# A load moved to another DMA queue, and three pieces of work moved within their chunks, in a chunked gated delta rule

**Profiler page.** The page is one execution under the profiler, slowest core; times in us unless marked ns, Lnnn a source line. Parts: engine busy times, 40 slices in busy tenths (PEclk is TensorE's granted clock), DMA queues, the critical chain, the costliest instruction groups (busy, mean ns, idle before and its releaser), DMA issues. The chain is left out here.

```text
span 3290.1 us, 51641 instructions
## 1 busy us (share of the span) xinstructions
PE 2764.6 (84%) x18582; PEld 1937.1 (59%) x18590; DVE 1925.4 (59%) x3979; ACT 1350.8 (41%) x2539; POOL 1440.9 (44%) x3255
## 2 busy tenths in 40 slices
PE   5677584678899989899999899999989989988497
PEld 2444262356666666666666666666666666666243
DVE  5455444455666666666666666666666666664413
ACT  4233132244444544444444445444444444542111
POOL 0110030355555555555555555555655565554100
PEclk9788796789888999999999999999989998999799
DMA  1110000333332333333333323333233333231000
GB/s 47 34 33 22 27 1 19 49 67 56 61 62 53 58 52 69 59 63 52 69 58 67 63 52 59 55 73 55 62 54 69 57 68 59 52 69 26 27 0 26
DMA packets 377461, 165.00 MB, mean 50 GB/s; under 512 B 278016, under 2 KB 360832, under 8 KB 376704
## 3 DMA queue, kind: packets, MB, share of 16 engines
q1 hardware_dynamic: 377216, 161.80, 26.2%
HBM read 134.75 MB, written 19.66 MB: 47 GB/s over the span
## 5 line engine op out<-in xcount | busy, mean ns | idle before, releaser
L1138 PE MATMUL psum<-x,d_w 128*128 128x512 f32 x1024 | 499.2, 612 | 43.1 <-DVE d_cv L1538 23.3
L1091 POOL TENSOR_TENSOR d_inv<-d_inv,d_prod 128x126 f32<-128x126 f32 (+22 forms) x992 | 364.4, 367 | 77.7
L1087 POOL TENSOR_TENSOR d_prod<-d_inv,d_blk 128x126 f32<-128x126 f32 (+22 forms) x992 | 349.3, 352 | 109.4 <-DMA d_blk<-blocks 34.2
L1399 ACT ACTIVATE d_Und<-psum,d_sc 128x128 f32<-128x128 f32 x448 | 139.8, 364 | 489.8 <-PE psum L1188 489.8
L1138 PEld LDWEIGHTS psum<-x,d_w 128*128 128x128 f32 x1024 | 188.1, 196 | 198.3 <-issue 146.5
L1147 PE MATMUL psum<-d_wz,x 128*128 128x256 f32 x1024 | 271.3, 388 | 0.0
L1582 DVE SCALAR_TENSOR_TENSOR d_rest<-psum,d_mine,d_V 128x128 f32<-128x128 f32 x448 | 135.6, 344 | 210.3 <-PE psum L1246 210.3
L1538 DVE SCALAR_TENSOR_TENSOR d_cv<-psum,d_taps,d_cv 128x1023 f32<-128x1023 f32 (+2 forms) x192 | 243.3, 1267 | 20.1 <-ACT d_cv L1407 18.8
L1594 DVE SCALAR_TENSOR_TENSOR d_S<-d_S,d_mine,psum 128x128 f32<-128x128 f32 x384 | 116.4, 345 | 235.0 <-PE psum L1202 234.0
L1178 PE MATMUL psum<-d_yq,d_wo 128*128 128x512 f32 x520 | 250.8, 616 | 0.8 <-ACT d_yq L1385 0.8
L1188 PE MATMUL psum<-d_rest,d_TT 128*128 128x128 f32 x896 | 160.9, 305 | 59.9 <-DVE d_rest L1582 59.9
(11 more groups left out here) (295 smaller groups left out, 6239.7 us busy)
## 6 DMA issues: line engine op xcount, KB each, us to landing
d_G<-rows SPq DMA_DIRECT2D x32, 1024.0 KB, 13.9
d_qe<-rows SPq DMA_DIRECT2D x32, 1024.0 KB, 12.8
d_blk<-blocks SPq DMA_DIRECT2D x64, 256.0 KB, 4.0
d_w<-in_w_heads SPq DMA_DIRECT2D x17, 512.0 KB, 3.7
d_inv<-seed SPq DMA_DIRECT2D x32, 256.0 KB, 2.6
blocks<-d_E SPq DMA_DIRECT2D x128, 64.0 KB, 2.1
solved<-d_inv SPq DMA_DIRECT2D x64, 128.0 KB, 7.4
d_TTc<-solved SPq DMA_DIRECT2D x128, 64.0 KB, 2.3
```

The lines of the kernel that those rows point to most:

```text
L1087: pool.tensor_tensor(prod, T[:, 0:m, j:j + 1].to_broadcast([P, m, w]), mid(A[:, j, j + 1:], m), ALU.mult).then_inc(solve_step, 1)
L1091: pool.tensor_tensor(T[:, 0:m, j + 1:], T[:, 0:m, j + 1:], prod, ALU.add).then_inc(solve_step, 1)
L1138: mm = pe.matmul(wide[:, j * W:(j + 1) * W], t.w[:, kt, w * P:(w + 1) * P], x[:, kt, b * L + j * W:b * L + (j + 1) * W], start=kt == 0, st ...
L1399: ins = act.activation(t.Und[:, c % 2, r * P:(r + 1) * P], banks[3][:, r * P:(r + 1) * P], ACT.Copy, scale=sc(b)[:, 2, c, r:r + 1])
```

**Timings so far.**

| what | value |
|---|---|
| median of 3 runs | 3322.95 us (3311.07 to 3324.41) |
| profiled execution, its own time | 3291.86 us |
| its span | 3290.1 us |
| TensorE busy | 2764.6 us (84%) |
| VectorE busy | 1925.4 us (59%) |
| ScalarE busy | 1350.8 us (41%) |
| GpSimd busy | 1440.9 us (44%) |
| mean granted TensorE clock | 0.897 of full |
| load of the decay rows G, 1024 KB, issue to landing | 13.9 us (median) |
| store of the solved blocks, 128 KB, issue to landing | 7.4 us (median) |
| store of the unsolved blocks, 64 KB, issue to landing | 2.1 us (median) |
| reload of the solved blocks, 64 KB, issue to landing | 2.3 us (median) |

**Reference program.**

```python
mixed = silu(causal_conv(hidden @ W_qkv, taps=4))        # q, k: 16 heads x 128; v: 32 heads x 128
q, k = l2norm(q), l2norm(k)
decay = exp((gj[..., :, None] - gj[..., None, :]) * tril) * tril      # per chunk, gj = cumsum(g)
attn = -((k * beta) @ k.T * decay)                       # strictly lower
attn = inverse by forward substitution                   # per chunk, a triangular solve
for j in chunks:                                         # sequential state S
    v_new = attn @ v_beta - (attn @ (k_beta * exp(g))) @ S
    out_j = exp(g) * q @ S + (q @ k.T * decay) @ v_new
    S = S * exp(g_last) + k_decayed.T @ v_new
y = rmsnorm(out * silu(hidden @ W_z)) @ W_out
```

**Change tried.** The load of G is taken from SyncE's list and issued by ScalarE in chunk 4, behind the squares of the keys, which stand ahead of `begin(2)` now and stood behind the gate of chunk 5 before. Of the two turns of the keys (`kt0`, `kt1`) and their copies, both in chunk 5, the first goes to the end of chunk 4. The last tap of the key's convolution, `tap(0, 3)`, goes from the end of chunk 1 to behind `take_keys(2)`; the other taps keep their places.

```diff
@@ -906,7 +906,7 @@
         names = (only(scan, "z0") + only(follow, "g1") + only(scan, "z1")
                  + only(follow, "vt0", "vt1") + only(scan, "z2") + only(follow, "vt2", "vt3") + only(scan, "z3")
                  + only(follow, "nq") + only(past, "pyt0", "pyt1") + only(scan, "z4") + only(past, "po0", "po1")
-                 + only(scan, "z5") + only(conv, "nk") + only(follow, "kt0", "kt1") + only(scan, "z6", "z7")
+                 + only(scan, "z5") + only(follow, "kt0") + only(conv, "nk") + only(follow, "kt1") + only(scan, "z6", "z7")
                  + only(follow, "x32") + only(scan, "yt0", "yt1") + only(follow, "y32") + only(scan, "o0", "o1"))
         base = before.uses if before else 0
         self.at = {n: base + i for i, n in enumerate(names)}
@@ -991,12 +991,6 @@
                     if past:
                         sp.wait_ge(spare_ready, at["po1"] + 1)
                     sp.dma_start(t.wo[:, :, :], row(a.w_out, h).rearrange("o p k f -> p (o k) f")).then_inc(wo_in, 16)
-                if conv:
-                    if follow:
-                        sp.wait_ge(PT_ready, z["PT_ready"] + 2)
-                    sp.dma_start(t.G[:, :, :, :].rearrange("p c r l -> p c (r l)"),
-                                 a.rows[0, b, :, bass.ds(R * hc, R), :].rearrange("c r l -> c (r l)").partition_broadcast(P)
-                                 ).then_inc(rows_in, 16)
                 if follow:
                     sp.wait_ge(solve_step, z["solve_step"] + STEPS)
                     for e in range(2):
@@ -1286,8 +1280,7 @@
                     if past and c == 3:
                         turn_y("pyt1", 1, 1)
                     if follow and c == 5:
-                        for i in range(2):
-                            turn(f"kt{i}", [cut(key(o), 4 * i + j) for j in range(4)])
+                        turn("kt1", [cut(key(o), 4 + j) for j in range(4)])
                     if scan:
                         if c < NC - 1:
                             state(c)
@@ -1296,6 +1289,8 @@
                             gate(c + 1)
                     if follow and c == 1:
                         turn_v(2)
+                    if follow and c == 4:
+                        turn("kt0", [cut(key(o), j) for j in range(4)])
                     if conv and c == 2:
                         piece(1, 2)
                         piece(1, 3)
@@ -1400,6 +1395,12 @@
                                                  scale=sc(b)[:, 2, c, r:r + 1])
                         ins.then_inc(decayed, 1)
                     act.activation(t.Un[:, c % 2, :], pair(banks[3]), ACT.Copy).then_inc(news_moved, 1)
+
+                def move_k(i):
+
+                    act.wait_ge(spare_ready, at[f"kt{i}"] + 1)
+                    act.activation(K(o)[:, 4 * i:4 * i + 4, :].rearrange("p c a -> p (c a)"), spare(f"kt{i}")[:, :],
+                                   ACT.Copy).then_inc(given(f"kt{i}"), 1)
 
                 def begin(s):
 
@@ -1447,6 +1448,16 @@
                         act.wait_ge(silu_done, z["silu_done"] + 1)
                         act.activation(t.yq[:, :], t.cq[:, :], ACT.Square).then_inc(q_squared, 1)
                     if conv and c == 4:
+                        if past:
+                            act.wait_ge(spare_ready, at["po1"] + 1)
+                        if follow:
+                            act.wait_ge(spare_ready, at["nq"] + 1)
+                            act.wait_ge(PT_ready, z["PT_ready"] + 2)
+                        act.wait_ge(key_done, z["key_done"] + 1)
+                        act.activation(t.yq[:, :], t.ck[:, :], ACT.Square).then_inc(key_squared, 1)
+                        act.dma_start(t.G[:, :, :, :].rearrange("p c r l -> p c (r l)"),
+                                      a.rows[0, b, :, bass.ds(R * hc, R), :].rearrange("c r l -> c (r l)").partition_broadcast(P)
+                                      ).then_inc(rows_in, 16)
                         begin(2)
                     if conv and c == 6:
                         if follow:
@@ -1454,10 +1465,7 @@
                             act.wait_ge(qe_ready, z["qe_ready"] + 1)
                         begin(3)
                     if follow and c == 5:
-                        for i in range(2):
-                            act.wait_ge(spare_ready, at[f"kt{i}"] + 1)
-                            act.activation(K(o)[:, 4 * i:4 * i + 4, :].rearrange("p c a -> p (c a)"), spare(f"kt{i}")[:, :],
-                                           ACT.Copy).then_inc(given(f"kt{i}"), 1)
+                        move_k(1)
                     if scan and c == 5:
                         act.wait_ge(gated, z["gated"] + 4)
                         if past:
@@ -1467,6 +1475,8 @@
                         square_y(first, 0)
                     if scan and c < NC - 1:
                         gate(c + 1)
+                    if follow and c == 4:
+                        move_k(0)
                     if conv and c == 2:
                         if follow:
                             act.wait_ge(spare_ready, at["vt3"] + 1)
@@ -1474,13 +1484,6 @@
                     if conv and c == 3:
                         act.wait_ge(tapped, z["tapped"] + 1)
                         act.activation(t.ck[:, :], t.ck[:, :], ACT.Silu).then_inc(key_done, 1)
-                    if conv and c == 4:
-                        if past:
-                            act.wait_ge(spare_ready, at["po1"] + 1)
-                        if follow:
-                            act.wait_ge(spare_ready, at["nq"] + 1)
-                        act.wait_ge(key_done, z["key_done"] + 1)
-                        act.activation(t.yq[:, :], t.ck[:, :], ACT.Square).then_inc(key_squared, 1)
                     if follow and c == 6:
                         act.wait_ge(spare_ready, at["x32"] + 1)
                         for rows, bank in ((slice(32, 64), banks[5]), (slice(96, 128), spare("x32"))):
@@ -1631,6 +1634,8 @@
                 for c in range(1, NC):
                     if scan:
                         take_keys(c)
+                    if conv and c == 2:
+                        tap(0, 3)
                     if follow and c == 1:
                         since(dve, roots, z["roots"])
                         move_v(0)
@@ -1672,7 +1677,8 @@
                         gate_y(c)
                     if conv and c in (1, 3):
                         tap(c // 2, 2)
-                        tap(c // 2, 3)
+                    if conv and c == 3:
+                        tap(1, 3)
                     if conv and c in (4, 6):
                         tap(c // 2, 1)
                     if conv and c == 5:
```

**Forecast.** The prediction took the chain from solve through store, reload and transposes to the joining matmuls as the bound, not TensorE; 2 us saved in each of 31 items gave 3322.95 - 62 = 3261 us, 3185 to 3345 in 8 of 10 cases.

**After the run.** The edit cost 0.96% of the run time.

The changed kernel takes 3351.02 us (median of 6 runs, 3338.05 to 3358.37); the kernel before took 3320.09 us beside it (6 runs, 3311.07 to 3324.41). The ratio is 1.0096, with a 95% interval of 1.0072 to 1.0121: about 1% slower, where 1.9% faster had been forecast.

What follows compares the result with a forecast made beforehand.

Steps and rivals of the forecast that it cites:

- what sets the period: Gated-delta stage: one chain from blocks to memory through solve, store, reload and transposes to joining matmuls spans the 75.49 us item.
- TensorE's saved short waits: Ahead of the joining matmuls: key-squares wait removed, 17.3 us in 16 items, perhaps half a microsecond per item around the tap.
- I estimate that the store comes 3 to 4 us earlier and that the reload gives back 1 to 2: Solved blocks' store and reload: rows no longer ahead in the queue, but sharing DMA engines; 2 us per item gained.
- The term of -2 us per item: Store and reload of the solved blocks: net gain of 2 us per item, 62 us over 31 items.
- The rows' start: Decay rows' load on the other queue: starts some 4 us later, after the squares in chunk 4.
- The stated way to a slower kernel: Store still waits for most later rows, landing near 1655; transposes some 1.5 us later, 3370 us; slower had chance 0.20.
- The sum: Whole kernel: 2 us per item over 31 items is 62 us; 3322.95 - 62 = 3261 us.

**Why the prediction was wrong.**

The forecast was 3261 us, 62 us faster; the kernel became 31 us slower by the medians. Times within an item are counted from its E, the weighted Gram matrix on VectorE; behind E come GpSimd's solve, the store and the reload of the solved blocks, VectorE's transposes, and TensorE's joining matmuls. They are means over the 31 items of one profiled execution of each kernel.

**The main cause of the slowdown is the later start of the decay rows' load in ScalarE's order.** It is issued behind chunk 4's scaling, for which ScalarE idles 4.70 us on TensorE, and so starts 1.84 us later than the last use of the old rows allows (32.82 against 30.98 us behind the item's E). The store and reload of the solved blocks stay behind it all the same, so the reload, the transposes and the joining matmuls come 1.6 to 1.8 us later. With only the issue moved ahead of that scaling, on the same queue, the kernel took 3291.19 us, 0.9975 of before, where the change had 1.0096: 1.2% of the kernel, some 40 us. Against the kernel before, the joining matmuls come 0.78 us later; 31 times that is 24 us, an estimate of the chain's part in the 31 us.

**Right: what sets the period.** The prediction said that this chain sets an item's length, and that TensorE's saved short waits only lengthen its wait at the joining matmuls. With the moved squares, turns and tap alone, that wait grew from 3.0 to 5.7 us per item and the kernel gained 0.24%.

**The step that failed: "I estimate that the store comes 3 to 4 us earlier and that the reload gives back 1 to 2".** It took for granted that a store in another queue than the rows gets past them. It doesn't. From the rows' issue to the reload's start it takes 16.64 us with the rows on SyncE's queue and 16.65 us on ScalarE's, at the same start and in the same order of work. The term of -2 us per item was +0.8 us: the reload started 0.80 us later, the rows 0.81 us. The Trainium skill (DMA: Bandwidth & Descriptors, "Issuing engines are not separate DMA queues") says that transfers share the same 16 DMA engines whoever starts them, and that several issuers save only time to issue; the 16.64 and 16.65 us agree with it. The same page ("Queues, rings and completion order") says that a DMA engine takes turns between its queues and drains a whole packet, of at most 64 descriptors (pieces to move), from one before it switches. No turn within the load is to be seen here; by an estimate from that ceiling there need be none, as the load's 1024 records are 64 to each of 16 engines, but no run shows how they are cut into packets.

In the traces with the load on ScalarE's queue, the load is 1024 records of 1 KB and 16 of 4 bytes, by their number one to an engine. In none of 155 items does a record of the store begin before the first of the 16 is out, and never have more than 128 of the store's 2048 records, a sixteenth, begun for each of the 16 that is out. So, as far as records without an engine's name can tell, every engine ends its share of the load before it begins the store. In the change the store's first record begins 5.7 us after the store's issue, and the reload 2.5 us after the load's last record.

**The rows' start was mis-sized, and in its reason.** The prediction had it some 4 us later, after the squares. It was 0.81 us later than before: the moved squares, turns and tap together brought the old rows' last use 1 us forward (30.97 against 32.01 us behind E, with these alone), and the load goes out ahead of the squares, behind the scaling. The stated way to a slower kernel (transposes 1.5 us later, 3370 us) was the right one, with the transposes 0.78 us later.

**The term that was missing: TensorE's clock behind the wait.** The sum counted a longer wait as free. From the first joining matmul to the next E the change takes 19.44 us, the kernel before 18.14: 1.30 of the 2.08 us by which an item grew between the two profiled executions. These lie 66.6 us apart, as that of before was one of its quickest, and the medians 31 us, so the clock's part by the medians is smaller; no run shows how much. With TensorE kept busy through the wait by twelve matmuls for nothing, this part took 15.7 us at full clock in 30 of 31 items, for the same work, but the twelve outlasted the wait and the kernel took 3323.53 us. With seven in the wait, and the rows as late as in the change, it took 3279.52 us, 0.9917 of before. The clock is not why the change is slower than the kernel before: with the order of work alone this part took nearly as long (19.21 us) and the kernel was no slower. There the joining matmuls came 0.97 us earlier and the part behind them took 1.07 us more, which is why the order of work gave so little. Of the 2.19 us per item that the earlier issue of the rows won back, 1.83 lie in the chain and 0.36 in this part.

What stays open is why the engines give the store no turn within the load, and whether a smaller or split load, or one issued behind the store, would let it pass; none of these was tried.

**What to carry to other kernels.**

A transfer that stands in the way of one on the critical chain may still stand there from another queue, as it did here: start it as early as its buffer allows, and look at what the new issuer waits for ahead of it. Before shortening the waits of an engine, see whether a later wait takes up what is saved; on TensorE one long wait in place of several short ones can cost about as much as it saves, because the matmuls behind it run at the lower clock, and those may be the ones on the chain.

**What the runs showed of the hardware that was not expected.**

- A store from SyncE's queue, issued some 8.8 us after a 1024 KB load of broadcast rows, took as long whether that load was on its own queue or on ScalarE's: 6.7 us median to landing in both (each of its two 128 KB parts), against 2.1 us for a 64 KB store of blocks that met no such load. With the load on ScalarE's queue, no record of the store began before the load's first 4-byte record was out, in 155 of 155 items.
- The granted clock of the joining matmuls and those behind them, up to the next E, went with the wait ahead of them: full in all 30 items whose wait twelve matmuls filled to its end, over 15.7 us; 0.75 over 18.86 us in an item where TensorE had stood for 8.99 us. Work for nothing, 7 matmuls in each item, made the whole kernel 1.8% quicker than the same kernel without it.
- A DMA issue in ScalarE's list went out at 1657.86 us, while the activation ahead of it in the list was still to run (1658.21) and 0.61 us before the squares that stand ahead of it (1658.47): the list's order doesn't hold a transfer back until the work ahead of it is done, but a wait in that list does. Placed ahead of the scaling that waits 4.70 us for TensorE, the same issue went out 1.84 us earlier in the item.
